# One exponential per graph with the true row maximum, and half of a running sum moved to VectorE in one pass

## The chip, the cores and the metric

The kernel runs on one core of a Trainium2 chip. A core has TensorE (PE, matmul into PSUM), VectorE (DVE), ScalarE (ACT), GpSimd (POOL) and SyncE (SP, which here issues all DMAs). The metric is the device time of one launch in microseconds (us), the median of several runs.

## The reference

`x` is 128 graphs of 128 nodes with 256 features, `adj` a 128x128 matrix per graph, all float32. A graph attention layer is followed by a mixture of eight three-layer networks; both have a layer norm before them and a residual around them.

```python
# graph layer, on h = layernorm(x)
Wh = einsum('bnd,df->bnf', h, W)
s1 = Wh @ a[:256, 0];  s2 = Wh @ a[256:, 0]
e = s1[:, :, None] + s2[:, None, :]
e = where(e > 0, e, 0.2 * e)
e = e + log(adj + 1e-6)
x = x + einsum('bij,bjf->bif', softmax(e, axis=-1), Wh)
# experts, on h = layernorm(x)
w = softmax(mean(h, axis=0) @ Wr + br)          # one weight per node and expert
h = relu(bn1(einsum('bfd,edh->bfeh', h, W1) + b1))
h = relu(bn2(einsum('bfeh,ehk->bfek', h, W2) + b2))
x = x + einsum('bfed,fe->bfd', einsum('bfeh,ehd->bfed', h, Wo) + bo, w)
```

The mean over the graphs, from which the gate `w` comes, needs every graph of the first layer.

## The kernel before

The work is cut into 32 groups (G) of four graphs (GB). It has two stages. The graph stage goes once over the groups and writes the result of each, `x1`, to a DRAM scratch. The expert stage goes over 32 tiles times 8 experts and is a chain of matmuls in split precision (a high and a low part of each operand, three matmuls for one). It starts when the graph stage has ended.

The graph stage is a software pipeline written by hand. Each engine has a `step(g, layer)` that does, in a fixed order, a part of the work of several groups: `ago(g, n)` is the group n steps back, `a` is one step back, `b` two, `t` three, `h` four, `nxt` one or two ahead. The engines meet through semaphores that count groups. `over_groups` unrolls six full steps (and two before them), runs a loop of 16 steps (layer 1: the weights w1 are loaded, combined in sums and split, with `wq_lo` on GpSimd in every second step and the four sums in the others), a loop of 8 steps (layer 2: w2 is split, `w_lo` on GpSimd in each), and unrolls the last four.

For a group the order of work is this:

- DVE takes statistics of x (`stats_1`, four `bn_stats`, L584, then `bn_aggr`, L598); GpSimd makes 1/sqrt of the variance with `pow` (`rstd_1`, L409); ACT normalises (`xn`, L514); PE transposes (L797); ACT copies (`xnT`, L571); PE multiplies with the weights (`project`, L745), which gives Wh, s1 in column D and s2 in column D+1; ACT copies (`wh`, L567).
- PE writes s2 of each graph into all rows of `ps_s` (L765). DVE takes its maximum over a row (`s2max`, L620). With it, in four operations of 128x4, it makes a bound of each row, the leaky value of s1 + max s2, and from that two biases (`neg_u` L623, `neg_m` L628, `exp_bias` L634 and L635). ACT makes two exponentials per graph from `ps_s`, one with slope 1 and one with slope 0.2 (L544, L546). DVE takes their maximum (`e_max`, L687), which is the exponential of the leaky value, and multiplies by adj + 1e-6 (`p_sb`, L694). DVE sums the rows (L701).
- PE transposes p (L757), ACT copies it (`pT`, L524), PE multiplies it by Wh (`ps_h`, L784), DVE divides and adds the residual (`x1`, L676). Its buffers are called h and w_bc in the profile, as they share memory with later tiles.
- DVE takes statistics of x1 (`stats_2` L592, L603), GpSimd stores the means (`mean_all`, L452) and makes 1/sqrt (`ve2` L453, `pow` L456). For the gate, the sum over all groups of x1 times its 1/sqrt runs along in `acc` (resb in the profile). One half, graphs 2 and 3 of the group, is scaled and added by GpSimd (`x1s_high`, L462, and L466). The other half is scaled by ACT (`x1s_low`, L531) and added by GpSimd (L444). The last two groups are added by `add_group` on DVE (L179), at the end.

Within DVE's step the four `stats_1` parts are placed between the dependent 128x4 operations, and the four `stats_2` parts between e_max, p and the row sum. SP's step loads x, stores x1, loads the residual and adj, and then the stage's weights, in that order, each behind a wait.

Of the kernel before, what the change touches and what calls it, by code (L numbers as in the profile page):

```python
# [20 lines left out]
ALU = mybir.AluOpType  # L21
# [17 lines left out]
def adj_ffn(nc, x, adj, gnn_w, gnn_a, wr, br, w1, b1, g1, be1, m1, v1, w2, b2, g2, be2, m2, v2, wo, bo, out):  # L39
# [17 lines left out]
    with ExitStack() as ctx:  # L57
# [127 lines left out]
        with ExitStack() as sa:  # L185
# [26 lines left out]
            s2max = sba("s2max", [P, GB])  # L212
            neg_u = sba("neg_u", [P, GB])
            neg_m = sba("neg_m", [P, GB])
            exp_bias = [sba(f"exp_bias{i}", [P, 2, GB]) for i in range(2)]
            e_sb = sba("e_sb", [P, 2, GB, N])
            e_max = sba("e_max", [P, GB, N])
# [7 lines left out]
            x1s_low = sba("x1s_low", [P, HB, D])  # L225
# [39 lines left out]
            s2max_done = sem("s2max_done", sa)  # L265
            neg_u_done = sem("neg_u_done", sa)
            neg_m_done = sem("neg_m_done", sa)
            bias_done = sem("bias_done", sa)
            e_max_done = sem("e_max_done", sa)
# [13 lines left out]
            x1s_low_done = sem("x1s_low_done", sa)  # L283
# [104 lines left out]
            def _(pool):  # L388
# [5 lines left out]
                nc.gpsimd.memset(acc[:, :, :], 0.0)  # L394
# [38 lines left out]
                def step(g, layer):  # L433
# [5 lines left out]
                    h = ago(g, 4)  # L439
                    if exists(h):  # L440

                        pool.wait_ge(x1s_low_done, num(h) + 1)
                        wait(pool, acc_low_done, num(h))
                        nc.gpsimd.tensor_tensor(acc[:, :HB, :], acc[:, :HB, :], x1s_low[:, :, :],  # L444
                                                ALU.add).then_inc(acc_low_done, 1)
                    t = ago(g, 3)
                    if exists(t) and not is_step(t, G - 1):
# [4 lines left out]
                        nc.gpsimd.tensor_tensor(mean_all[:, num(t), :], mv2[p][:, :, 0], ones_cols[:, :], ALU.mult)  # L452
# [46 lines left out]
            def _(act):  # L499
# [18 lines left out]
                def step(g, layer):  # L518
# [6 lines left out]
                    t = ago(g, 4)  # L525
                    if exists(t):

                        act.wait_ge(rstd2_done, num(t) + 1)
                        wait(act, acc_low_done, num(t))
                        for b4 in range(HB):  # L530
                            last = nc.scalar.activation(x1s_low[:, b4, :], x1[t[1]][:, b4, :], ACT.Copy,  # L531
                                                        scale=rstd_all[:, num(t), b4:b4 + 1])
                        last.then_inc(x1s_low_done, 1)
# [3 lines left out]
                    a = ago(g, 1)  # L537
                    if exists(a):
                        r = a[1]
                        act.wait_ge(bias_done, num(a) + 1)  # L540
                        wait(act, e_max_done, num(a))

                        for b4 in range(GB):
                            nc.scalar.activation(e_sb[:, 0, b4, :], ps_s[:, b4, :], ACT.Exp,  # L544
                                                 bias=exp_bias[r][:, 0, b4:b4 + 1])
                            last = nc.scalar.activation(e_sb[:, 1, b4, :], ps_s[:, b4, :], ACT.Exp,  # L546
                                                        bias=exp_bias[r][:, 1, b4:b4 + 1], scale=SLOPE)
                        last.then_inc(e_done, 1)
# [29 lines left out]
            def _(dve):  # L578
# [27 lines left out]
                def step(g, layer):  # L606
# [10 lines left out]
                    if exists(a):  # L617

                        dve.wait_ge(s2b_ready, num(a) + 1)
                        nc.vector.tensor_reduce(s2max[:, :], ps_s[:, :, :], AX_X, ALU.max).then_inc(s2max_done, 1)  # L620
                        stats_part(0)
                        dve.wait_ge(s2max_done, num(a) + 1)
                        nc.vector.scalar_tensor_tensor(out=neg_u[:, :], in0=s2max[:, :], scalar=-1.0,  # L623
                                                       in1=wh[r][:, :, D], op0=ALU.mult,
                                                       op1=ALU.subtract).then_inc(neg_u_done, 1)
                        stats_part(1)
                        dve.wait_ge(neg_u_done, num(a) + 1)
                        nc.vector.scalar_tensor_tensor(out=neg_m[:, :], in0=neg_u[:, :], scalar=SLOPE,  # L628
                                                       in1=neg_u[:, :], op0=ALU.mult,
                                                       op1=ALU.min).then_inc(neg_m_done, 1)  # L630
                        stats_part(2)
                        dve.wait_ge(neg_m_done, num(a) + 1)
                        wait(dve, e_done, num(a) - 1)
                        nc.vector.tensor_tensor(exp_bias[r][:, 0, :], wh[r][:, :, D], neg_m[:, :], ALU.add)  # L634
                        nc.vector.scalar_tensor_tensor(out=exp_bias[r][:, 1, :], in0=wh[r][:, :, D], scalar=SLOPE,  # L635
                                                       in1=neg_m[:, :], op0=ALU.mult,
                                                       op1=ALU.add).then_inc(bias_done, 1)
                        stats_part(3)
                    else:
                        for b4 in range(GB):  # L640
                            stats_part(b4)
                    if is_step(g, G - 1):
                        dve.wait_ge(rstd2_done, 1)
# [657 lines left out]
```

## Time and profile before

| | us |
|---|---|
| median of 3 runs (2500.14 to 2605.57) | 2500.86 |
| the profiled execution | 2498.69 |
| its span | 2496.9 |

| engine | busy us | share of the span |
|---|---|---|
| PE (matmul) | 2395.4 | 96% |
| DVE | 1758.3 | 70% |
| ACT | 1657.6 | 66% |
| POOL | 520.9 | 21% |

TensorE's granted clock is 0.992 of full speed in the mean. The page's chain that ended last is 84% TensorE, nearly all in the expert stage. In its 40 slices of the span, the first five to six show DVE at 9 tenths or more and the DMA engines at 5 to 6 tenths, and the others TensorE at 9 and the DMA engines at 0.

A duration in the profile includes what an instruction waits after it has been started. Instructions of one engine overlap by some 0.06 to 0.09 us, so the distance from one start to the next is a little less than the duration.

### The profile page before, as it was taken

Reading aid. Unit: us, or ns where it says so; the run is one execution under the profiler, and the core shown is the slowest. Engines: PE = TensorE matmul, PEld = TensorE weight load, DVE = VectorE, ACT = ScalarE, POOL = GpSimd, SP = SyncE. Lnnn points to the kernel's source line nnn. Section 1 sums busy time; section 2 is a strip of 40 time slices with the busy share of each in tenths; the row PEclk is TensorE's granted clock in tenths of the full one; section 3 lists DMA queues with packets and bytes.
Section 4 is the critical chain, followed back from the end, with each engine's and each line's share of the span. In section 5 each row is a group of like instructions: output and inputs, shape, how many; then the busy total and the mean of one; then the engine's idle time right before and its main releaser. Section 6 shows DMA issues by size and latency. Waiting matters only on the chain.

```text
span 2496.9 us, 45276 instructions
## 1 busy us (share of the span) xinstructions
PE 2395.4 (96%) x16304; PEld 2208.3 (88%) x16304; DVE 1758.3 (70%) x2512; ACT 1657.6 (66%) x2526; POOL 520.9 (21%) x548
## 2 busy tenths in 40 slices
PE   7877769999999999999999999999999999999999
PEld 6666658999999999999999999999999999999998
DVE  6999966666666666666666666666666666666665
ACT  6777746666666666666666666666666666666665
POOL 5888852111111100110111111111111101110110
PEclk9999989999999999999999999999999999999999
DMA  5666620000000000000000000000000000000000
GB/s 183 197 191 193 199 95 26 27 26 25 25 25 25 25 25 25 23 19 18 15 25 25 25 25 25 25 25 25 25 25 25 25 25 25 22 20 18 16 18 26
DMA packets 91178, 116.16 MB, mean 47 GB/s; under 512 B 4700, under 2 KB 78856, under 8 KB 91144
## 3 DMA queue, kind: packets, MB, share of 16 engines
q1 hardware_dynamic: 91144, 115.73, 14.4%
q8 instruction: 19, 0.31, 0.1%
q14 instruction: 15, 0.12, 0.0%
HBM read 82.16 MB, written 33.55 MB: 46 GB/s over the span
## 4 chain that ended last, share of the span: by engine, by line
PE 84%; DVE 1%; ACT 0%; issue 0%; ACTq 0%; DVEq 0%
PE ps_y L1201 29%; PE ps_wide L171 29%; PE ps_wide L1183 26%; PE ps_t L132 1%; DVE h_lo L1088 0%; PE ps_y L1249 0%; DVE h L1095 0%; DVE z L1081 0%; ACT h_hi L990 0%; DVE x1t L124 0%; DVE feat_sum L1121 0%; ACT v L995 0%; DVE resb L179 0%; DVE z L1071 0%; DVE h_lo L1103 0%
## 5 line engine op out<-in xcount | busy, mean ns | idle before, releaser
L995 ACT ACTIVATE v<-ps_wide,bn_cols 128x256 f32<-128x256 f32 x768 | 434.3, 565 | 398.8 <-PE ps_wide L1183 271.5
L1003 ACT ACTIVATE h<-ps_wide,bn_cols 128x512 f32<-128x512 f32 x512 | 399.1, 780 | 327.3 <-PE ps_wide L171 327.2
L1201 PE MATMUL ps_y<-wo_lo,h_hi 128*128 128x256 f32 x2048 | 578.8, 283 | 0.0
L1201 PE MATMUL ps_y<-wo_hi,h_hi 128*128 128x256 f32 x2048 | 577.1, 282 | 1.6 <-DVE h_lo L1103 1.6
L1201 PE MATMUL ps_y<-wo_hi,h_lo 128*128 128x256 f32 x2048 | 578.3, 282 | 0.0
L1183 PE MATMUL ps_wide<-xq_hi,wq_hi 128*128 128x256 f32 x1792 | 505.5, 282 | 15.4 <-PEq L185 9.9
L1183 PE MATMUL ps_wide<-xq_lo,wq_hi 128*128 128x256 f32 x1792 | 509.2, 284 | 0.0
L1183 PE MATMUL ps_wide<-xq_hi,wq_lo 128*128 128x256 f32 x1792 | 506.6, 283 | 0.0
L1103 DVE TENSOR_TENSOR h_lo<-h,h_hi 128x1024 fp32r<-128x1024 f32 x256 | 318.3, 1243 | 242.2 <-ACT h_hi L1009 242.2
L1081 DVE SCALAR_TENSOR_TENSOR z<-ps_wide,bn_cols,v 128x512 f32<-128x512 f32 x256 | 192.4, 752 | 318.1 <-PE ps_wide L1183 318.1
L171 PE MATMUL ps_wide<-h_hi,w_hi 128*128 128x512 f32 x1024 | 404.0, 395 | 2.1 <-DVE h_lo L1088 2.1
L171 PE MATMUL ps_wide<-h_lo,w_hi 128*128 128x512 f32 x1024 | 405.7, 396 | 0.0
L171 PE MATMUL ps_wide<-h_hi,w_lo 128*128 128x512 f32 x1024 | 405.6, 396 | 0.0
L973 POOL TENSOR_TENSOR resb<-resb,bias_out 128x1024 f32<-128x1024 f32 x32 | 84.2, 2633 | 1535.8 <-DMA resb<-x_scratch 1535.8
L1088 DVE SCALAR_TENSOR_TENSOR h_lo<-z,h_hi 128x1024 fp32r<-128x1024 f32 x256 | 315.8, 1233 | 117.8 <-ACT h_hi L990 117.7
L1201 PEld LDWEIGHTS ps_y<-wo_hi,h_hi 128*128 128x128 f32 x2048 | 386.5, 189 | 1.9 <-DVE h_lo L1103 1.8
L1201 PEld LDWEIGHTS ps_y<-wo_hi,h_lo 128*128 128x128 f32 x2048 | 387.3, 189 | 0.0
L1201 PEld LDWEIGHTS ps_y<-wo_lo,h_hi 128*128 128x128 f32 x2048 | 386.4, 189 | 0.0
L1183 PEld LDWEIGHTS ps_wide<-xq_hi,wq_hi 128*128 128x128 f32 x1792 | 340.6, 190 | 28.0 <-issue 10.7
L1183 PEld LDWEIGHTS ps_wide<-xq_hi,wq_lo 128*128 128x128 f32 x1792 | 337.9, 189 | 10.0
L1183 PEld LDWEIGHTS ps_wide<-xq_lo,wq_hi 128*128 128x128 f32 x1792 | 339.5, 189 | 0.0
L1095 DVE TENSOR_TENSOR h<-h,w_bc 128x1024 f32<-128x1024 f32 x256 | 313.3, 1224 | 7.8 <-ACT w_bc L1037 4.9
(136 smaller groups left out, 3270.7 us busy)
## 6 DMA issues: line engine op xcount, KB each, us to landing
x_sb<-in_x SPq DMA_DIRECT2D x32, 512.0 KB, 3.5
res<-in_x SPq DMA_DIRECT2D x32, 512.0 KB, 4.5
x1t<-x_scratch SPq DMA_DIRECT2D x32, 512.0 KB, 3.3
resb<-x_scratch SPq DMA_DIRECT2D x32, 512.0 KB, 3.3
out<-resb SPq DMA_DIRECT2D x32, 512.0 KB, 3.0
adj_sb<-in_adj SPq DMA_DIRECT2D x32, 256.0 KB, 3.9
x_scratch<-h SPq DMA_DIRECT2D x16, 512.0 KB, 3.5
x_scratch<-w_bc SPq DMA_DIRECT2D x16, 512.0 KB, 3.0
```

What stands on the lines that cost most here:

```text
L132: last = nc.tensor.transpose(ps_x[:, c, b4 * N:(b4 + 1) * N], x1t[:, b4, c * P:(c + 1) * P], ident[:, :])
L171: mm = nc.tensor.matmul(acc_ps, w[:, i, c, cols], s[:, c, :], start=start and n == 0, stop=stop and n == len(terms) - 1)
L973: nc.gpsimd.tensor_tensor(resb[:, :, :], resb[:, :, :], bias_out[:, None, :].to_broadcast([P, GB, D]), ALU.add).then_inc(resb_done, 1)
L995: nc.scalar.activation(v[:, slot, :], ps_l1[:, 0, 0:H], ACT.Identity, bias=bn_cols[:, 1, cols], scale=bn_cols[:, 0, cols]).then_inc(done, 1)
L1003: nc.scalar.activation(h2[:, m, :], ps_l2[:, m, :], ACT.Relu, bias=bn_cols[:, 3, cols], scale=bn_cols[:, 2, cols]).then_inc(r2_done, 1)
L1081: nc.vector.scalar_tensor_tensor(out=z[:, 0, :], in0=ps_l1[:, 1, :], scalar=bn_cols[:, 0, C * e:C * e + 1], in1=v[:, 0:2, :].rearrange("p ...
L1088: nc.vector.scalar_tensor_tensor(out=h1_lo[:, :, :], in0=z[:, :, :], scalar=0.0, in1=h1_hi[:, :, :].bitcast(F32), op0=ALU.max, op1=ALU.sub ...
L1095: nc.vector.tensor_tensor(h2w[:, :, :].rearrange("p c (b n) -> p (c b) n", n=N), h2[:, :, :].rearrange("p c (b n) -> p (c b) n", n=N), w_b ...
L1103: nc.vector.tensor_tensor(h2_lo[p][:, :, :], h2w[:, :, :], h2_hi[p][:, :, :].bitcast(F32), ALU.subtract).then_inc(lo2_done, 1)
L1183: mm = nc.tensor.matmul(out_ps, w[:, e, q, :], x[:, q, :], start=start and n == 0, stop=stop and n == len(terms) - 1, skip_group_check=True)
L1201: mm = nc.tensor.matmul(ps_y[:, b4, :], h[:, c, cols], w[:, e, c, :], start=(e == 0 and k == 0 and b4 % per_bank == 0), stop=(e == E - 1 a ...
```

## The change

The softmax of a group uses one exponential per graph. ACT adds s1 to `ps_s` (four times, `s_sb`), DVE takes the leaky value in one pass (`l_sb` = max(0.2 s, s)) and its negated row maximum (`neg_m`), ACT takes the exponential of `l_sb` with that bias (four times). s2max, the four 128x4 operations, four of the eight exponentials and `e_max` go. On ACT `normalise` now stands between the adds and the exponentials.

The half of the gate's sum that ACT scaled and GpSimd added is done by DVE, in two operations of 128x256 that scale and add at once. They stand in DVE's step behind the last `stats_1` part. The means are stored by ACT instead of GpSimd.

```diff
@@ gpsimd, step @@
-                    h = ago(g, 4)
-                    if exists(h):
-
-                        pool.wait_ge(x1s_low_done, num(h) + 1)
-                        wait(pool, acc_low_done, num(h))
-                        nc.gpsimd.tensor_tensor(acc[:, :HB, :], acc[:, :HB, :], x1s_low[:, :, :],
-                                                ALU.add).then_inc(acc_low_done, 1)
...
-                        nc.gpsimd.tensor_tensor(mean_all[:, num(t), :], mv2[p][:, :, 0], ones_cols[:, :], ALU.mult)
@@ scalar, step @@
-                    t = ago(g, 4)
-                    if exists(t):
-
-                        act.wait_ge(rstd2_done, num(t) + 1)
-                        wait(act, acc_low_done, num(t))
-                        for b4 in range(HB):
-                            last = nc.scalar.activation(x1s_low[:, b4, :], x1[t[1]][:, b4, :], ACT.Copy,
-                                                        scale=rstd_all[:, num(t), b4:b4 + 1])
-                        last.then_inc(x1s_low_done, 1)
+                    a = ago(g, 1)
+                    if exists(a):
+                        r = a[1]
+                        act.wait_ge(s2b_ready, num(a) + 1)
+                        wait(act, l_done, num(a))
+                        for b4 in range(GB):
+                            last = nc.scalar.activation(s_sb[:, b4, :], ps_s[:, b4, :], ACT.Identity,
+                                                        bias=wh[r][:, b4, D:D + 1])
+                        last.then_inc(s_done, 1)
+                    t = ago(g, 3)
+                    if exists(t) and not is_step(t, G - 1):
+                        act.wait_ge(stats2_done, num(t) + 1)
+                        nc.scalar.activation(mean_all[:, num(t), :], mv2[t[1]][:, :, 0],
+                                             ACT.Copy).then_inc(mean2_done, 1)
                     nxt = ago(g, -1)
                     if exists(nxt):
                         normalise(nxt)
-                    a = ago(g, 1)
                     if exists(a):
-                        r = a[1]
-                        act.wait_ge(bias_done, num(a) + 1)
-                        wait(act, e_max_done, num(a))
+                        act.wait_ge(neg_m_done, num(a) + 1)
+                        wait(act, p_done, num(a))
 
                         for b4 in range(GB):
-                            nc.scalar.activation(e_sb[:, 0, b4, :], ps_s[:, b4, :], ACT.Exp,
-                                                 bias=exp_bias[r][:, 0, b4:b4 + 1])
-                            last = nc.scalar.activation(e_sb[:, 1, b4, :], ps_s[:, b4, :], ACT.Exp,
-                                                        bias=exp_bias[r][:, 1, b4:b4 + 1], scale=SLOPE)
+                            last = nc.scalar.activation(e_sb[:, b4, :], l_sb[:, b4, :], ACT.Exp,
+                                                        bias=neg_m[:, b4:b4 + 1])
                         last.then_inc(e_done, 1)
@@ vector, step @@
-                        dve.wait_ge(s2b_ready, num(a) + 1)
-                        nc.vector.tensor_reduce(s2max[:, :], ps_s[:, :, :], AX_X, ALU.max).then_inc(s2max_done, 1)
                         stats_part(0)
...
                         stats_part(1)
...
+                        dve.wait_ge(s_done, num(a) + 1)
+                        wait(dve, e_done, num(a))
+                        nc.vector.scalar_tensor_tensor(out=l_sb[:, :, :], in0=s_sb[:, :, :], scalar=SLOPE,
+                                                       in1=s_sb[:, :, :], op0=ALU.mult,
+                                                       op1=ALU.max).then_inc(l_done, 1)
                         stats_part(2)
...
+                        dve.wait_ge(l_done, num(a) + 1)
+                        nc.vector.tensor_reduce(neg_m[:, :], l_sb[:, :, :], AX_X, ALU.max,
+                                                negate=True).then_inc(neg_m_done, 1)
                         stats_part(3)
...
-
+                    h = ago(g, 4)
+                    if exists(h) and not is_step(h, G - 2) and not is_step(h, G - 1):
+                        dve.wait_ge(rstd2_done, num(h) + 1)
+                        dve.wait_ge(acc_low_done, num(h) + 1)
+                        dve.wait_ge(mean2_done, num(h) + 1)
+                        for b4 in range(HB):
+                            last = nc.vector.scalar_tensor_tensor(out=acc[:, b4, :], in0=x1[h[1]][:, b4, :],
+                                                                  scalar=rstd_all[:, num(h), b4:b4 + 1],
+                                                                  in1=acc[:, b4, :], op0=ALU.mult, op1=ALU.add)
+                        last.then_inc(acc_low_done, 1)
...
-                        wait(dve, x1s_low_done, num(b) - 1)
...
                         dve.wait_ge(e_done, num(a) + 1)
-                        nc.vector.tensor_tensor(e_max[:, :, :], e_sb[:, 0, :, :], e_sb[:, 1, :, :],
-                                                ALU.max).then_inc(e_max_done, 1)
                         if with_stats:
                             stats_2(b, 0)
-                        dve.wait_ge(e_max_done, num(a) + 1)
                         dve.wait_ge(adj_loaded[r], 16 * (a[0] + 1))
                         wait(dve, pT_ready, num(a))
                         nc.vector.scalar_tensor_tensor(out=p_sb[:, :, :], in0=adj_sb[r][:, :, :], scalar=ADJ_EPS,
-                                                       in1=e_max[:, :, :], op0=ALU.add,
+                                                       in1=e_sb[:, :, :], op0=ALU.add,
                                                        op1=ALU.mult).then_inc(p_done, 1)
@@ tensor, step @@
                         pe.wait_ge(wh_copied, num(a) + 1)
-                        wait(pe, e_done, num(a))
-                        wait(pe, s2max_done, num(a))
+                        wait(pe, s_done, num(a))
```

## Rows read from the trace of the kernel before

**Rows 1.** Busy time by stretch: length, each engine's busy us, clock, DMA share, GB/s

```profile
74.00:239.00 165.00, 128.86 (x704) 108.16 (x704) 161.19 (x465) 126.96 (x281) 146.15 (x201) 0.98 0.61 191
352.70:2496.90 2144.20, 2127.85 (x14865) 1984.13 (x14865) 1440.26 (x1573) 1403.53 (x1960) 245.25 (x168) 1.00 0.07 24
```

**Rows 2.** DVE in order of time, L694: start us, duration us, engine, line, operation

```profile
53.29 1.42 DVE L694 SCALAR_TENSOR_TENSOR p_sb<-adj_sb,e_max 128x512 f32<-128x512 f32 x1
62.84 1.42 DVE L694 SCALAR_TENSOR_TENSOR p_sb<-adj_sb,e_max 128x512 f32<-128x512 f32 x1
...
185.22 1.57 DVE L694 SCALAR_TENSOR_TENSOR p_sb<-adj_sb,e_max 128x512 f32<-128x512 f32 x1
...
205.79 1.57 DVE L694 SCALAR_TENSOR_TENSOR p_sb<-adj_sb,e_max 128x512 f32<-128x512 f32 x1
```

**Rows 3.** DVE in order of time, one period of the second loop

```profile
268.15 1.42 DVE L694 SCALAR_TENSOR_TENSOR p_sb<-adj_sb,e_max 128x512 f32<-128x512 f32 x1
...
271.21 0.69 DVE L620 TENSOR_REDUCE s2max<-ps_s 128x4 f32<-128x512 f32 x1
...
272.56 1.01 DVE L628 SCALAR_TENSOR_TENSOR neg_m<-neg_u 128x4 f32<-128x4 f32 x1
...
273.83 0.97 DVE L634 TENSOR_TENSOR exp_bias<-wh,neg_m 128x4 f32<-128x4 f32 x1
274.72 0.15 DVE L635 SCALAR_TENSOR_TENSOR exp_bias<-wh,neg_m 128x4 f32<-128x4 f32 x1
...
275.33 0.35 DVE L598 BATCH_NORM_AGGREGATE mv<-st 128x2 f32<-128x6 f32 x4
...
277.44 0.68 DVE L687 TENSOR_TENSOR e_max<-e_sb 128x512 f32<-128x512 f32 x1
...
278.38 1.42 DVE L694 SCALAR_TENSOR_TENSOR p_sb<-adj_sb,e_max 128x512 f32<-128x512 f32 x1
```

**Rows 4.** DVE and GpSimd in order of time, at the tail of the stage

```profile
317.71 0.67 DVE L694 SCALAR_TENSOR_TENSOR p_sb<-adj_sb,e_max 128x512 f32<-128x512 f32 x1
317.74 1.51 POOL L456 TENSOR_TENSOR rstd_all<-ve,minus_half 128x4 f32<-128x4 f32 x1
```

**Rows 5.** GpSimd in order of time, the same period as rows 3

```profile
271.15 1.04 POOL L462 TENSOR_TENSOR x1s_high<-h,rstd_all 128x512 f32<-128x512 f32 x1 [0.18 <-POOL rstd_all L456]
272.27 1.28 POOL L466 TENSOR_TENSOR resb<-resb,x1s_high 128x512 f32<-128x512 f32 x1
273.50 1.27 POOL L489 TENSOR_TENSOR w_lo<-w_stage,w_hi 128x512 f32 x1
...
277.46 1.79 POOL L444 TENSOR_TENSOR resb<-resb,x1s_low 128x512 f32<-128x512 f32 x1
...
279.81 0.20 POOL L453 TENSOR_TENSOR ve<-mv,eps_cols 128x4 f32<-128x4 f32 x1
280.18 1.02 POOL L456 TENSOR_TENSOR rstd_all<-ve,minus_half 128x4 f32 x1 [0.17 <-POOL ve L453]
```

**Rows 6.** Groups by line, first 352 us: shapes, count, busy us, mean ns, idle before

```profile
L179 DVE SCALAR_TENSOR_TENSOR resb<-h,rstd_all,resb 128x256 f32<-128x256 f32 x4 | 1.6, 472 | 0.0
...
L514 ACT ACTIVATE xn<-x_sb,nb,rstd 128x256 f32<-128x256 f32 x128 | 66.0, 588 | 0.0
```

**Rows 7.** TensorE and ACT in order of time, the same period as rows 3

```profile
270.12 1.06 PE L765 MATMUL ps_s<-ident,wh 128*128 128x128 f32 x8
...
274.90 0.37 ACT L544 ACTIVATE e_sb<-ps_s,exp_bias 128x128 f32<-128x128 f32 x1 [0.92 <-DVE exp_bias L635]
275.17 0.36 ACT L546 ACTIVATE e_sb<-ps_s,exp_bias 128x128 f32<-128x128 f32 x1
```

**Rows 8.** GpSimd in order of time, first loop

```profile
190.72 2.09 POOL L484 TENSOR_TENSOR wq_lo<-w_stage,wq_hi 128x896 f32 x1
```

**Rows 9.** SP's x load in the first loop, and its time to landing (190 to 200 us)

```profile
194.52 0.45 SPq L332 DMA_DIRECT2D x_sb<-in_x  x1
...
x_sb<-in_x SPq DMA_DIRECT2D x1, 512.0 KB, 4.6
```

More of the change, by code:

```diff
@@ L211, in adj_ffn @@
             wh = [sba(f"wh{i}", [P, GB, D + 2]) for i in range(2)]
-            s2max = sba("s2max", [P, GB])
-            neg_u = sba("neg_u", [P, GB])
             neg_m = sba("neg_m", [P, GB])
-            exp_bias = [sba(f"exp_bias{i}", [P, 2, GB]) for i in range(2)]
-            e_sb = sba("e_sb", [P, 2, GB, N])
-            e_max = sba("e_max", [P, GB, N])
+            s_sb = sba("s_sb", [P, GB, N])
+            l_sb = sba("l_sb", [P, GB, N])
+            e_sb = sba("e_sb", [P, GB, N])
             p_sb = sba("p_sb", [P, GB, N])
@@ L224, in adj_ffn @@
             ve2 = sba("ve2", [P, GB])
-            x1s_low = sba("x1s_low", [P, HB, D])
             x1s_high = sba("x1s_high", [P, HB, D])
@@ L264, in adj_ffn @@
             s2b_ready = sem("s2b_ready", sa)
-            s2max_done = sem("s2max_done", sa)
-            neg_u_done = sem("neg_u_done", sa)
+            s_done = sem("s_done", sa)
+            l_done = sem("l_done", sa)
             neg_m_done = sem("neg_m_done", sa)
-            bias_done = sem("bias_done", sa)
-            e_max_done = sem("e_max_done", sa)
+            mean2_done = sem("mean2_done", sa)
             e_done = sem("e_done", sa)
@@ L282, in adj_ffn @@
             ve2_done = sem("ve2_done", sa)
-            x1s_low_done = sem("x1s_low_done", sa)
             x1s_high_done = sem("x1s_high_done", sa)
@@ L393, in _ @@
                 nc.gpsimd.memset(minus_one[:, :], -1.0)
-                nc.gpsimd.memset(acc[:, :, :], 0.0)
+                nc.gpsimd.memset(acc[:, :, :], 0.0).then_inc(acc_low_done, 1)
                 pool.wait_ge(bn_step, 1)
@@ L617, in step @@
                     if exists(a):
-                        dve.wait_ge(s2b_ready, num(a) + 1)
-                        nc.vector.tensor_reduce(s2max[:, :], ps_s[:, :, :], AX_X, ALU.max).then_inc(s2max_done, 1)
                         stats_part(0)
[L622 to L625, printed above, removed]
                         stats_part(1)
[L627 to L630, printed above, removed]
-                        stats_part(2)
[L632 to L637, printed above, removed]
+                        dve.wait_ge(s_done, num(a) + 1)
[3 more added lines that the diff above has]
+                                                       op1=ALU.max).then_inc(l_done, 1)
+                        stats_part(2)
+                        dve.wait_ge(l_done, num(a) + 1)
+                        nc.vector.tensor_reduce(neg_m[:, :], l_sb[:, :, :], AX_X, ALU.max,
+                                                negate=True).then_inc(neg_m_done, 1)
                         stats_part(3)
@@ L643, in step @@
                         dve.wait_ge(rstd2_done, 1)
+                        dve.wait_ge(mean2_done, 1)
                         tile_normalise(dve, 0, range(HB))
@@ L717, in _ @@
                 last.then_inc(last_stats_done, 1)
-                dve.wait_ge(acc_low_done, G - 2)
+                dve.wait_ge(acc_low_done, G - 1)
                 dve.wait_ge(acc_high_done, G - 2)
```

## The prediction

> **What bounds the kernel now.** I first read busy time by stretch [rows 1]. From 352.7 us to the end TensorE is busy 2127.85 of 2144.20 us, and the diff changes no instruction there. The first 352.7 us, 14% of the span, are the graph stage. In its long middle the vector engine (DVE) is busy 161.19 of 165.00 us, TensorE 128.86 and ScalarE (ACT) 126.96. So the stage goes at DVE's pace, and the change can win or lose only there.
>
> Next I read the ends of DVE's probability product (L694, "p"), one per group of four graphs [rows 2]. A period is the time from one p end to the next. It is 9.55 us in the unrolled start (54.71 to 64.26). In the first loop, which also prepares w1, two groups take 20.57 us (186.79 to 207.36), 10.29 each. In the second loop, which prepares w2, it is 10.23 us (269.57 to 279.80) [rows 3]. The 32 groups are 3 early ones while the pipeline fills, 3 unrolled ones at the full period, 16 with the first loop's work, 7 with the second's, 3 at the tail.
>
> Third, DVE in order of time in the second loop [rows 3]. It hardly idles, but part of its "busy" time is waiting: neg_m on 128x4 takes 1.01 us and exp_bias (L634) 0.97, where the next exp_bias (L635), as small, takes 0.15; p takes 1.42, and 0.67 elsewhere [rows 4]. GpSimd's rows [rows 5] say why. neg_m ends at 273.57, where L466 ends (273.55); exp_bias at 274.80, where w_lo ends (274.77); p runs its last 0.55 us after L444 (277.46+1.79 = 279.25). The DVE operations that stretch read two tensors in SBUF; the reduction of PSUM does not stretch. The reverse holds too: L444 starts 0.02 behind e_max and takes 1.79 us, 0.5 more than L466 of the same size. So a two-input DVE operation and a GpSimd operation shut each other out, and the first to start runs to its end. Lost per period: 0.86+0.83+0.75 = 2.44 us; own work 10.23-2.44 = 7.79 us.
>
> **What the edits cost on DVE** (start to start, about 0.07 us under the duration). Removed: s2max 0.61, four 128x4 operations at 0.07, e_max 0.61 [rows 3]: 1.5 us. Added: the leaky maximum l, 128x512 with two SBUF inputs like e_max, 0.60; the negated row maximum, a reduction like s2max, 0.60; two 128x256 accumulate steps, for which L179 takes 472 ns each [rows 6], 0.81 for the two. Sum 2.0. Own work rises by 0.5 us to 8.3. GpSimd loses L444 and mean_all; ACT loses two scalings and four exponentials and gets four 128x128 adds (s_sb) and a 128x4 copy of the means. That copy, the accumulate steps' waits for rstd2 and mean2 and TensorE's wait for s_done instead of e_done ask for results a period old: they cost nothing while they stay that old.
>
> **Where the new chain waits.** Put 0 at a p end. TensorE's ps_s is complete at 270.12+1.06-269.57 = 1.61 [rows 7]. Before, DVE's s2max began there. Now ACT's four adds stand between. The trace has no such add. Below: the exponentials on the same 128x128 of PSUM, 0.37 us, 0.27 start to start [rows 7], 1.15 for four. Above: xn, twice the size from SBUF, 588 ns [rows 6], about 2.06 for four. I take 1.15, the row of the same shape and source. So s_sb is there at 2.85; DVE has ended its two statistics at 2.35 and idles 0.5. Behind the waiting l stand two more statistics, the row maximum, the accumulate steps and the aggregates, for which GpSimd waits, then ACT. l runs to 3.51, a statistic of 0.34 fills, the row maximum starts at 3.78, another statistic follows, the accumulate steps run from 4.71 to 5.52, the reciprocal takes 0.1, and the first aggregate, A, starts at 5.65. From A to p's start it was 278.38-275.33 = 3.05; without e_max 2.44; p ends at A+3.11. A period without any lock: 8.77 us.
>
> ACT is hidden: xn from 2.9 to 5.0, then four exponentials, whose bias (row maximum) is there at 4.5. They read SBUF now: 1.15 us by [rows 7], at most 2.06 by xn, so done by 6.2 to 7.1. DVE asks for them at A+2.11 = 7.8; the slack is at least 0.7, and with it gone each further 0.1 us costs 3 us over the groups. The Trainium skill ("VectorE: DVE Perf Modes", the section on the TRN2 errata) gives ScalarE 224 fixed cycles from SBUF against 172 from PSUM, at 1.2 GHz an estimate of 0.04 us more per exponential; by that figure too the slack holds.
>
> **Locks after.** GpSimd's operation behind its first pow chain starts at A+2.13 (277.46-275.33). That was L444; now it is ve2, with the second pow 0.37 later [rows 5]: A+2.50. p starts at A+2.44, just ahead. Where a pow meets a p that is just ahead [rows 4], it takes 1.51 us and ends 1.54 behind p's start: here A+3.98. Then come x1s_high and L466 (a gap of 0.18, 1.12 to the next start, 1.28 [rows 5]), so L466 ends at A+6.56, 3.45 behind the p end. l wants to start at 2.85 and so ends at 3.45+0.55 = 4.00: a stall of 0.49.
>
> Second loop: w_lo (1.27 us) follows l to 5.2, when the accumulate steps start anyway. Period 8.77+0.49 = 9.25, before 10.23: 7 x -0.98 = -6.9 us.
> First loop: wq_lo (2.09 us [rows 8]) runs from 3.95 to 6.04 and stalls the first accumulate step by 0.7: 9.97. In the other half of the groups four small sums on GpSimd stand in that place; their price is between nothing and that 0.7, I take 0.4: 9.65. Mean 9.81, before 10.29: 16 x -0.48 = -7.7 us.
> Start: three groups at 9.25 instead of 9.55, -0.9; three early ones, which meet no lock before, pay the extra work, 3 x 0.5 = +1.5. Tail: nothing, as TensorE and ACT latency set it.
> x loads: in the first loop SP issues an x load at 194.52, 7.7 behind the p end, and it lands 4.6 later [rows 9], at 12.3. The statistics want it at 11.05+2.25 = 13.3 before, at 9.97+1.57 = 11.5 after. It is late by 0.8, of which DVE's idle 0.5 takes most: 8 times, +1 us together (0 to 6).
> Sum: -6.9-7.7+0.6+1 = -13.0 us on the profiled execution's 2498.69 (span 2496.9): 2485.7. The median of the runs shown, 2500.86, stands 2.2 above that execution: 2488.
>
> **Rivals.**
> Slower: the second pow gets in ahead of p. The margin is 0.06 us. Whether a two-input operation is held while a pow computes no row shows. If it is, p ends at A+3.52+0.55 = A+4.07 instead of A+3.11, L466 ends 2.36 behind it, wq_lo runs to 4.4, l ends at 4.95, and with 2.14 from there to A the period is 11.16 (10.0 in the other half); second loop 10.36. That is 16 x +0.3, 7 x +0.13 and +2 at the start: +8 us, 2509. It decides from the point where p starts later than A+2.50. The Trainium skill ("SBUF — State Buffer", Who interferes with whom) says that whoever issues first gets the shared pair "for the whole instruction"; for L466 and w_lo the rows agree, for a pow no row of this trace can show it.
> Lighter locks: pow gets in ahead and holds nothing while it computes. L466 then ends at A+6.10, 2.99 behind p, l is hardly stalled, the second loop runs at 8.8, the first at 9.35: -10-15-1 = -26 us, 2475. For it: 128x4 is read at once. Against: pow itself waits for p [rows 4].
> Dear adds: s_sb costs like xn, s_done is at 3.7, l ends at 4.45 instead of 4.0: 26 x +0.45 = +12 on my sum, 2500, no change. Against: half the columns of xn.
>
> **Chances.** My forecast 0.50 (its own range 2482 to 2495), lighter locks 0.20, pow ahead and holding 0.17, dear adds 0.13. The range takes in all but the slower rival: 2472 to 2504. A step of 2%, about what a measurement of this kernel can tell from no change, is 50 us, or 1.6 us per group. No case reaches it; 0.02 to each side for what I have not seen, 0.96 within.
>
> **What would show it.** The first L1183 near 340 us instead of 352.7; p (L694) at 0.67 instead of 1.42; DVE idle about 0.5 before l, released by ACT's s_sb; l near 1.1 with its end 0.55 behind L466's; an accumulate step stretched behind wq_lo; the second pow (L456) at 1.5 instead of 1.02. p at 1.5 would be the slower rival; pow at 1.02 with p at 0.67 the lighter one; four adds over 1.6 us the last. I am wrong as a whole if most of DVE's idle time stands behind ACT's exponentials or an x load: then DVE isn't the pace any more.

## The result and the profile after

| | before | after |
|---|---|---|
| median of the runs, us | 2500.5 | 2531.6 |
| profiled execution, us | 2498.69 | 2529.41 |
| its span, us | 2496.9 | 2527.6 |

The changed kernel takes 1.0126 of the time before (95% interval 1.0111 to 1.0141), 31 us more. One of the four runs before, at 2605.57 us, was in a slower state and is left out of this ratio. Forecast were 2488 us, 13 less, in a range of 2472 to 2504. The time lies outside the range and on the other side of "before".

Busy time by stretch, after (length, then PE, PEld, DVE, ACT and POOL busy, clock, DMA share, GB/s). It answers to [rows 1]:

```profile
74.00:239.00 165.00, 122.59 (x641) 102.32 (x639) 120.87 (x397) 105.97 (x241) 105.76 (x154) 0.96 0.53 169
383.50:2527.60 2144.10, 2127.68 (x14865) 1984.43 (x14865) 1440.14 (x1573) 1403.65 (x1960) 246.43 (x168) 1.00 0.07 24
```

The expert stage is what it was: 2127.68 of 2144.10 us, 2127.85 of 2144.20 before. The graph stage ends at 383.4 instead of 352.7, and that is the whole loss. In its middle DVE is busy 120.87 of 165.00 us and was busy 161.19. TensorE and ACT fell too. The stage is longer and no engine is full, so the engines are waiting for each other.

The ends of p (L694 before, L680 after), read as in [rows 2], say where the time came from:

| stretch, by the groups that end in it | before | after | forecast change | change |
|---|---|---|---|---|
| start to the 6th | 73.9 | 80.8 | +0.6 | +7.0 |
| 7th to 22nd (w1 prepared) | 165.1 | 182.0 | -7.7 | +16.9 |
| 23rd to 29th (w2 prepared) | 71.4 | 78.6 | -6.9 | +7.2 |
| 30th to 32nd | 27.5 | 27.9 | 0 | +0.4 |

Every period at full pace is about 1 us longer. In the last two stretches it is 11.38 and 11.23 us in the mean, where 9.81 and 9.25 were forecast. What do the engines wait for? The longest waits of the first 390 us, after (engine, line, releaser: us in total, times, longest):

```profile
POOL ve L400 <- DVE mv L586: 123.4, 32, 6.4
ACT mean_all L524 <- DVE mv L591: 106.4, 31, 3.9
DVE st L580 <- ACT e_sb L534: 57.0, 28, 2.3
...
DVE st L572 <- DMA x_sb<-in_x: 24.7, 28, 5.7
DVE l_sb L611 <- ACT s_sb L518: 24.1, 25, 3.6
```

DVE, which set the pace, now waits 57.0 us for ACT's exponentials, 2.0 us in each period. And ACT waits 106.4 us at one small instruction, the new copy of the means, for DVE. GpSimd's 123.4 us cost nothing by themselves, as it has little to do. One period of the second loop, after, in order of time: DVE, then ACT, then PE.

```profile
283.97 0.68 DVE L680 SCALAR_TENSOR_TENSOR p_sb<-adj_sb,e_sb 128x512 f32<-128x512 f32 x1
...
289.67 0.67 DVE L616 TENSOR_REDUCE neg_m<-l_sb 128x4 f32<-128x512 f32 x1
...
291.73 0.35 DVE L591 BATCH_NORM_AGGREGATE mv<-st 128x2 f32<-128x6 f32 x4
291.99 1.63 DVE L665 SCALAR_TENSOR_TENSOR w_bc<-ps_th,rinv,res 128x256 f32<-128x256 f32 x4
...
295.66 0.43 DVE L580 BATCH_NORM_STATS2 st<-w_bc 128x6 f32<-128x256 f32 x1 [2.04 <-ACT e_sb L534]
296.00 0.73 DVE L680 SCALAR_TENSOR_TENSOR p_sb<-adj_sb,e_sb 128x512 f32<-128x512 f32 x1
...
299.64 0.69 DVE L611 SCALAR_TENSOR_TENSOR l_sb<-s_sb 128x512 f32<-128x512 f32 x1 [0.43 <-ACT s_sb L518]
...
302.64 0.35 DVE L591 BATCH_NORM_AGGREGATE mv<-st 128x2 f32<-128x6 f32 x4
```

```profile
292.21 0.21 ACT L524 ACTIVATE mean_all<-mv 128x4 f32 x1 [3.51 <-DVE mv L591]
292.38 2.07 ACT L501 ACTIVATE xn<-x_sb,nb,rstd 128x256 f32<-128x256 f32 x4
294.36 1.26 ACT L534 ACTIVATE e_sb<-l_sb,neg_m 128x128 f32<-128x128 f32 x4
...
298.38 1.14 ACT L518 ACTIVATE s_sb<-ps_s,wh 128x128 f32<-128x128 f32 x4
```

```profile
296.79 0.66 PE L743 MATMUL ps_pT<-ident,p_sb 128*128 128x128 f32 x4 [1.18 <-DVE p_sb L680]
297.28 1.06 PE L750 MATMUL ps_s<-ident,wh 128*128 128x128 f32 x8
```

Follow the starts. DVE aggregates the statistics of x1 at 291.73. The copy of the means starts 0.13 behind its end (292.21-292.08). Only then xn (2.07), whose inputs are a step old, and then the exponentials (1.26), whose bias was there at 289.67+0.67 = 290.34, 4 us before they start. DVE, at 295.66, gets the exponentials, makes p, TensorE transposes it and writes ps_s, ACT adds s1 (1.14), DVE makes l, and the rest of its step leads to the same aggregate at 302.64. This is a closed ring through all three engines, 302.64-291.73 = 10.91 us long, and none of its parts lies beside another.

Some periods are longer still, 12.1 us, every third in the second loop. These are PE's rows of one of them, and behind the dots the last two of a period of the usual length (10.8 us):

```profile
282.48 1.09 PE L782 MATMUL ps_th<-ident,xn 128*128 128x128 f32 x8 [1.97 <-ACT xn L501]
284.70 1.11 PE L743 MATMUL ps_pT<-ident,p_sb 128*128 128x128 f32 x4 [1.13 <-DVE p_sb L680]
285.61 1.91 PE L750 MATMUL ps_s<-ident,wh 128*128 128x128 f32 x8
...
307.75 0.66 PE L743 MATMUL ps_pT<-ident,p_sb 128*128 128x128 f32 x4 [1.13 <-DVE p_sb L680]
308.24 1.06 PE L750 MATMUL ps_s<-ident,wh 128*128 128x128 f32 x8
```

The windows from 284 to 288 and from 296 to 300:

```profile
284.00:288.00 4.00, 3.30 (x14) 3.21 (x15) 2.98 (x8) 2.89 (x6) 2.92 (x3) 0.57 0.95 312
296.00:300.00 4.00, 3.21 (x21) 2.99 (x22) 3.42 (x9) 3.52 (x8) 3.01 (x3) 1.00 0.97 346
```

From 284 to 288 TensorE's granted clock is 0.57, near the lower of its levels (1.2 of 2.4 GHz), and ps_s takes 1.91 us instead of 1.06. In a ring without slack these 0.85 us, and 0.45 of ps_pT (1.11 for 0.66), appear nearly whole in the period. About eight periods have this, each some 1.2 us longer: by this estimate 9 of the 31 us. No run isolates that part. What makes the clock fall just there is open: TensorE had idled 1.97 and 1.13 us before, but ahead of the last two rows it idled 1.98 and 1.13 us, and ps_s takes 1.06.

### The profile page after: what moved, and what is told of

The parts are those of the page before. It is cut to its first block, busy times and chain, and to the rows that moved or that the text cites. A ratio compares the mean times of both kernels' runs of the same rounds, so it can differ in the third digit from the quotient of the medians.

```text
span 2527.6 us, 45081 instructions
## 1 busy us (share of the span) xinstructions
PE 2404.7 (95%) x16304; PEld 2216.9 (88%) x16304; DVE 1711.2 (68%) x2444; ACT 1639.1 (65%) x2497; POOL 463.9 (18%) x487
## 4 chain that ended last, share of the span: by engine, by line
PE 83%; DVE 1%; ACT 0%; issue 0%; ACTq 0%; DVEq 0%
PE ps_y L1186 29%; PE ps_wide L171 28%; PE ps_wide L1168 25%; PE ps_t L132 1%; DVE h_lo L1073 0%; PE ps_y L1234 0%; DVE h L1080 0%; DVE z L1066 0%; ACT h_hi L975 0%; DVE x1t L124 0%; DVE feat_sum L1106 0%; ACT v L980 0%; DVE resb L179 0%; DVE z L1056 0%; DVE h_lo L1088 0%
```

## The experiments

Theory: the copy of the means asks for an aggregate of the same step, not for one a period old, and everything behind it in ACT's queue waits with it. Rivals: the softmax half costs time by itself (a longer chain), or the accumulate half does, or the locks between DVE and GpSimd did not ease.

### 1. The copy behind the exponentials

```diff
 # scalar, step
-                    t = ago(g, 3)
-                    if exists(t) and not is_step(t, G - 1):
-                        act.wait_ge(stats2_done, num(t) + 1)
-                        nc.scalar.activation(mean_all[:, num(t), :], ...)
                     nxt = ago(g, -1)
                     if exists(nxt): normalise(nxt)
                     ...                          # the four exponentials
+                    t = ago(g, 3)
+                    if exists(t) and not is_step(t, G - 1):
+                        act.wait_ge(stats2_done, num(t) + 1)
+                        nc.scalar.activation(mean_all[:, num(t), :], ...)
```

> The change, with one thing moved: ACT's copy of the means (128x4) stands behind the four exponentials instead of ahead of xn. Theory A: in the changed kernel that copy waits for aggregate_2 of the same step, which DVE does late in its step, so xn and the exponentials start only then and DVE idles some 2.1 us for e_done in each period. Then this kernel comes to the time of the prediction's walk, 2480 to 2495 us, with no idle time of DVE behind the exponentials and periods near 9.3 (second loop) and 9.8 us (first). Theory B: the new chain adds, leaky maximum, row maximum, exponentials is itself too long for a period. Then it stays within 5 us of the changed kernel's 2531.

Measured 2492.8 us, 0.9974 (0.9964 to 0.9983) of the time before. One instruction of 0.2 us, moved behind xn and the exponentials, gives 39 us. The waits of its first 350 us:

```profile
DVE l_sb L611 <- ACT s_sb L518: 33.3, 32, 2.3
...
DVE st L572 <- DMA x_sb<-in_x: 17.0, 5, 6.1
...
ACT mean_all L535 <- DVE mv L591: 15.1, 28, 1.2
```

DVE's wait for the exponentials is gone, and so is ACT's long one. What is left is DVE's wait before l, 1.0 us each time. The second loop's period is 9.9 us and the first's 10.3 in the mean, both longer than the expectation had them (9.3 and 9.8).

### 2. The means on GpSimd again

```diff
 # gpsimd, step, ahead of ve2
+                        nc.gpsimd.tensor_tensor(mean_all[:, num(t), :], mv2[p][:, :, 0], ones_cols[:, :],
+                                                ALU.mult).then_inc(mean2_done, 1)
 # scalar, step: the copy is gone
```

> The change, with the means stored by GpSimd again, as in the kernel before (ahead of ve2). Theory A: the wait for aggregate_2 leaves ACT, so DVE's idle time behind the exponentials goes, as in the run with the copy moved; GpSimd's chain gets 0.2 us longer, so L466 ends later and l stalls more: 2485 to 2500 us, 0 to 8 above that run. Theory B: within 5 us of 2531.

2484.2 us, 0.9939 (0.9922 to 0.9955). That is 8.6 us less than experiment 1, though GpSimd does more; the expectation had it 0 to 8 us above. Experiments 9 to 12 are about this difference.

### 3. The copy alone, put into the kernel before

```diff
 # before.py: mean_all leaves GpSimd; scalar, step, ahead of normalise(nxt)
+                    t = ago(g, 3)
+                    if exists(t) and not is_step(t, G - 1):
+                        act.wait_ge(stats2_done, num(t) + 1)
+                        nc.scalar.activation(mean_all[:, num(t), :], ...)
```

> The kernel before, with the copy of the means alone moved from GpSimd to ACT, to the place that the change gives it (ahead of xn). Theory A: xn and the eight exponentials now start behind aggregate_2 (275.95 in the period of rows 3), 2.0 + 2.0 us later e_done is there at 280.2 where DVE asked for it at 277.44: about +2.7 us per period, 26 periods, +60 to +75 us, 2560 to 2575. Theory B: the copy costs nothing, 2495 to 2505.

2584.6 us, 1.0339 (1.0322 to 1.0356): 84 us more, and a period of 13.53 us nearly throughout. The direction is as expected, the size above it. From its trace:

```profile
ACT mean_all L537 <- DVE mv L608: 91.6, 27, 3.5
...
287.33 1.45 DVE L693 TENSOR_TENSOR e_max<-e_sb 128x512 f32<-128x512 f32 x1 [2.91 <-ACT e_sb L551]
...
291.41 1.92 PE L771 MATMUL ps_s<-ident,wh 128*128 128x128 f32 x8
...
293.37 0.69 DVE L625 TENSOR_REDUCE s2max<-ps_s 128x4 f32<-128x512 f32 x1 [1.33 <-PE ps_s L771]
...
74.00:239.00 165.00, 120.42 (x541) 104.30 (x542) 115.84 (x354) 96.98 (x226) 108.56 (x139) 0.81 0.46 150
```

DVE waits 2.91 us for the exponentials, of which there are eight to a group here. What the expectation left out is that s2max then waits 1.33 us for ps_s, which takes 1.92 us (1.06 before [rows 7]), as TensorE's granted clock is 0.58 from 290 to 292 us; it is 0.81 over the long middle, 0.98 before [rows 1]. How much of the 84 us is the clock's no run isolates. Neither half of the change is in this kernel, so the copy is enough by itself to make it slower.

### 4 and 5. Each half alone

Experiment 4 has the softmax of the change. The low half of the sum is scaled by ACT (now behind the adds of s1) and added by GpSimd, and the means are GpSimd's. Experiment 5 is the kernel before with the accumulate steps of the change, and nothing else.

```diff
 # experiment 5, on before.py
 # gpsimd and scalar, step: x1s_low and its addition are gone
 # vector, step, behind stats_part(3)
+                    h = ago(g, 4)
+                    if exists(h) and not is_step(h, G - 2) and not is_step(h, G - 1):
+                        dve.wait_ge(rstd2_done, num(h) + 1)
+                        dve.wait_ge(acc_low_done, num(h) + 1)
+                        for b4 in range(HB):
+                            last = nc.vector.scalar_tensor_tensor(out=acc[:, b4, :], ...)
+                        last.then_inc(acc_low_done, 1)
 # experiment 4, on after.py, takes these lines away and puts back
+                            last = nc.scalar.activation(x1s_low[:, b4, :], x1[t[1]][:, b4, :], ACT.Copy, ...)
+                        nc.gpsimd.tensor_tensor(acc[:, :HB, :], acc[:, :HB, :], x1s_low[:, :, :], ALU.add)
```

> Half of the change: the softmax by one exponential. The other half is undone: ACT scales and GpSimd adds the low half of the sum, behind s_sb on ACT, and GpSimd stores the means. Theory A: DVE's own work is 7.79-1.5+1.2 = 7.5 us and 0.5 idle; p is stalled by L444 again (0.75), l by L466 (0.5 or more): about 9.2 to 9.6 us per period, 2480 to 2500. Theory B (the chain is too long): above 2515.

> The other half of the change alone, on the kernel before: the low half of the sum by two DVE operations, softmax with two exponentials as before, means stored by GpSimd. Theory A (each half pays by itself, and only the place of the copy on ACT costs): p is free of L444 (0.67 instead of 1.42), own work 7.79+0.81 = 8.6, neg_m and exp_bias still stall behind L466 and the weight operations: 9.9 us per period in both loops, 2488 to 2500. Theory B (DVE being the bound, 0.8 us more work on it costs more than the lock gives back): 2505 to 2525.

Softmax alone: 2493.4 us, 0.9973 (0.9963 to 0.9983). Sum alone: 2494.2 us, 0.9975 (0.9966 to 0.9985). Each half is a small gain, 7 and 6 us, and both together without the fresh copy (experiment 2) gain 16. So two of the rivals fall: neither half costs time. Each gains less per period than its expectation had: 10.1 and 10.0 us in the two loops in experiment 4 (9.2 to 9.6 expected), 10.2 and 10.0 in experiment 5 (9.9 expected).

### 6. The copy where it was, but of means one step older

```diff
 # scalar, step
-                    t = ago(g, 3)
-                    if exists(t) and not is_step(t, G - 1):
+                    t = ago(g, 4)
+                    if exists(t):
                         act.wait_ge(stats2_done, num(t) + 1)
 # and one copy for group G - 2 behind the loop
```

> The change with the copy of the means left at its place on ACT, ahead of xn, but of the group one step older, whose statistics are a whole period old. Theory A: what costs is only how fresh the copied result is; with an old one ACT doesn't wait, 0.15 us of ACT work, and the time is that of the runs with the copy moved: 2480 to 2495, ACT idle ahead of mean_all near 0. Theory B: it is the order of ACT's work or the copy itself: 2525 to 2535.

2493.6 us, 0.9976 (0.9966 to 0.9985), the same as experiment 1. Its group of the copy, beside that of after (busy us and mean ns, then idle before it with the releaser):

```profile
L524 ACT ACTIVATE mean_all<-mv 128x4 f32 (+1 forms) x30 | 6.6, 221 | 0.0
```

```profile
L524 ACT ACTIVATE mean_all<-mv 128x4 f32 (+1 forms) x31 | 6.4, 206 | 106.4 <-DVE mv L591 106.4
```

The instruction, its engine, its place and its cost are those of after. Only the age of what it reads differs, and 106.4 us of idle time turn to nothing. So neither the place by itself nor ACT's 0.2 us of work costs the time. It costs because the result is fresh and the urgent work stands behind the wait for it; experiment 1 takes away the second, this one the first, and each gives 38 or 39 us (here 2531.6-2493.6).

### 7 and 8. Filling DVE's wait before l

In experiments 1, 2 and 6 DVE idles for s_sb while two statistics of x stand behind l. Experiment 7 is experiment 2 with all four ahead of it. Experiment 8 also puts the accumulate steps behind the aggregates.

```diff
 # vector, step
                         stats_part(1)
+                        stats_part(2)
+                        stats_part(3)
                         dve.wait_ge(s_done, num(a) + 1)
                         ...                      # l_sb
-                        stats_part(2)
                         ...                      # neg_m
-                        stats_part(3)
```

> The change with the means on GpSimd, and all four statistics of the next group ahead of the leaky maximum instead of two. In the run with the means on GpSimd, DVE idles 0.6 us ahead of l and l then waits for L466's counterpart until 3.43 behind the p end. Theory A: statistics fill that time, the period of the second loop falls from 9.34 to 8.8 to 9.0, 2468 to 2478. Theory B: the ring p, transposes, adds, maximum is the bound and not DVE's work: no gain, 2482 to 2488.

> As the run with four statistics ahead, and the two accumulate steps behind the aggregates instead of ahead of them, so that GpSimd gets its statistics 0.8 us earlier and the accumulate steps stand behind w_lo. Theory A: the lock on w_lo and wq_lo goes from the accumulate steps, but GpSimd's later operations come earlier and meet l instead: within 6 us of the run before it. Theory B (the locks only sum up what GpSimd has to do): the same or 5 to 10 us faster.

Experiment 7: 2473.4 us, 0.9896 (0.9879 to 0.9912), 27 us below the kernel before, 58 below the changed one and 11 below experiment 2; the second loop's period is 9.1 us (8.8 to 9.0 expected). Experiment 8: 2476.7 us, 0.9902 (0.9886 to 0.9919). The place of the accumulate steps makes no difference that these intervals show. In experiment 7's trace DVE goes from the statistics into l with no idle time:

```profile
268.56 1.39 DVE L569 BATCH_NORM_STATS2 st<-x_sb 128x6 f32<-128x256 f32 x4
269.98 1.08 DVE L610 SCALAR_TENSOR_TENSOR l_sb<-s_sb 128x512 f32<-128x512 f32 x1
```

### 9 to 12. Who gets in first, l or the weight split

Experiments 1 and 2 differ in an order behind the p of each group. In experiment 1 GpSimd's w_lo starts 2.72 us behind the p end (265.33) and ahead of l:

```profile
268.05 1.28 POOL L476 TENSOR_TENSOR w_lo<-w_stage,w_hi 128x512 f32 x1
...
268.24 1.63 DVE L611 SCALAR_TENSOR_TENSOR l_sb<-s_sb 128x512 f32<-128x512 f32 x1 [0.67 <-ACT s_sb L518]
```

In experiment 2 the copy of the means stands ahead of the second pow, which so starts behind p and takes 1.42 us instead of 1.01 (rows in the last section). w_lo then starts 3.39 us behind the p end (266.65), and behind l:

```profile
269.47 1.16 DVE L608 SCALAR_TENSOR_TENSOR l_sb<-s_sb 128x512 f32<-128x512 f32 x1 [0.59 <-ACT s_sb L520]
...
270.04 1.73 POOL L478 TENSOR_TENSOR w_lo<-w_stage,w_hi 128x512 f32 x1
```

Theory: this order is the difference of 8.6 us. The test is to keep experiment 1 and make w_lo and wq_lo wait for l.

```diff
 # gpsimd, step, ahead of wq_lo and ahead of w_lo
+                        pool.wait_ge(l_done, num(g))          # experiments 9 and 10
+                        pool.wait_ge(l_done, num(g) + 1)      # experiments 11 and 12
 # experiments 10 and 12 also have all four statistics ahead of l, as in 7
```

> The run with the copy moved behind the exponentials, and GpSimd's w_lo and wq_lo each wait until the leaky maximum l of the same step is done. Nothing else differs. Theory A: in that run w_lo and wq_lo start just ahead of l (by 0.2 us) and hold it 0.95 and 1.8 us, and this order, not GpSimd's amount of work, makes its loops 9.9 and 10.4 us; with l first, l takes 0.7, w_lo costs the accumulate steps nothing to 0.4 and wq_lo 0.7 to 1.1: 2475 to 2485. Theory B: the lock is only passed on from l to the accumulate steps: 2490 to 2495.

> As the run before it, with all four statistics ahead of l. If both gains stand, 2465 to 2474, at or below the fastest run so far (2473.4); if the accumulate steps, now 0.7 us nearer to l, meet the whole of wq_lo, 2474 to 2480.

> The run with the copy moved behind the exponentials, with the wait of GpSimd's w_lo and wq_lo on l one step later than in the two runs before, where it named the l of one step back, which had long been done, so that nothing changed its place. Theory A: in the run with the copy moved w_lo and wq_lo start 0.2 us ahead of l and hold it 0.95 and 1.8 us; with l first, l takes 0.7, w_lo fits between l and the accumulate steps, wq_lo holds these by 0.8: second loop 8.9 to 9.1 instead of 9.9, the half of the first loop with wq_lo 9.7 to 9.9 instead of 10.7: 2476 to 2482. Theory B: the lock is only passed on from l to the accumulate steps: 2489 to 2495.

> As the run before it, with all four statistics ahead of l. The accumulate steps are then 0.7 us nearer to l and meet w_lo (0.5 us) and wq_lo (1.3 us): second loop 8.8 to 9.1, first loop's wq_lo half 9.6 to 9.9: 2466 to 2474, at or a little below the fastest run so far (2473.4). If the lock is only passed on, 2474 to 2479.

| experiment | us | ratio to before (95%) |
|---|---|---|
| 9: 1 + waits for the earlier l | 2493.6 | 0.9975 (0.9964 to 0.9987) |
| 10: 9 + statistics ahead | 2477.8 | 0.9908 (0.9892 to 0.9925) |
| 11: 1 + waits for the next l | 2478.4 | 0.9911 (0.9893 to 0.9929) |
| 12: 11 + statistics ahead | 2473.7 | 0.9886 (0.9869 to 0.9904) |

Experiment 9 tested nothing. The count that it waits for belongs to the l of a step earlier, and w_lo still got in first, at 268.24 ahead of l at 268.43:

```profile
268.24 1.27 POOL L478 TENSOR_TENSOR w_lo<-w_stage,w_hi 128x512 f32 x1
...
268.43 1.63 DVE L613 SCALAR_TENSOR_TENSOR l_sb<-s_sb 128x512 f32<-128x512 f32 x1 [0.68 <-ACT s_sb L520]
```

Experiment 10 is therefore experiment 1 with the statistics ahead, and they gain 15 us there, less than was expected of both remedies together (2465 to 2474 us). Experiment 11 has the order that was meant:

```profile
267.34 0.69 DVE L613 SCALAR_TENSOR_TENSOR l_sb<-s_sb 128x512 f32<-128x512 f32 x1 [0.58 <-ACT s_sb L520]
...
268.24 1.28 POOL L478 TENSOR_TENSOR w_lo<-w_stage,w_hi 128x512 f32 x1 [0.92 <-DVE l_sb L613]
...
269.21 0.98 DVE L638 SCALAR_TENSOR_TENSOR resb<-w_bc,rstd_all,resb 128x256 f32<-128x256 f32 x2
```

l takes 0.69 instead of 1.63, and w_lo runs beside the statistics and the row maximum, which it doesn't hold; 14 us below experiment 1 by the order alone. That is more than the 8.6 us in question, since in experiment 2 l still takes 1.16 us: L455, the addition ahead of w_lo, holds it. So the order is enough to explain the difference; that it is the whole of it is not shown. Both remedies together (12) give 19 us over experiment 1, not 15 and 14, and so what experiment 7 gives. The fastest kernels of the study are 7 and 12, and their intervals overlap.

## Why the prediction was wrong

**What bounds the kernel, the removed and the added work: held.** The expert stage is unchanged. The new operations cost what was said, after:

```profile
L611 DVE SCALAR_TENSOR_TENSOR l_sb<-s_sb 128x512 f32<-128x512 f32 x32 | 22.5, 703 | 24.6 <-ACT s_sb L518 24.1
L518 ACT ACTIVATE s_sb<-ps_s,wh 128x128 f32<-128x128 f32 x128 | 36.3, 367 | 11.8 <-PE ps_s L750 11.8
L534 ACT ACTIVATE e_sb<-l_sb,neg_m 128x128 f32<-128x128 f32 x128 | 40.5, 387 | 0.0
L636 DVE SCALAR_TENSOR_TENSOR resb<-h,rstd_all,resb 128x256 f32<-128x256 f32 x30 | 13.0, 475 | 0.0
```

The four adds take 1.14 us (forecast 1.15), an accumulate step 475 ns (472), the four exponentials 1.26 us (between 1.15 and 2.06). The rival of dear adds is out.

**The step that failed** is the sentence that the copy of the means, with the waits of the accumulate steps and of TensorE, asks "for results a period old: they cost nothing while they stay that old". For the accumulate steps it is so: they have no idle time in the row above. For the copy it is not. In ACT's step it waits for `stats2_done` of `ago(g, 3)`. DVE makes that count with `aggregate_2(t)`, whose `t` is `ago(g, 3)` as well: the same step, and late in it. The copy had been put in one sentence with two waits that are old, and was not looked up. The kernel before had this reader on GpSimd, where only ve2 and the chain of the gate's sum stand behind it. Now xn and the exponentials do.

**"ACT is hidden" fell with it.** Its exponentials were to be done by 6.2 to 7.1 us behind a p end. In the period shown, one of those at the lower clock, p had ended at 283.97+0.68 = 284.65, and they were done at 294.36+1.26 = 295.62: 11.0 us behind it. In the period before they were done 9.9 us behind (283.59-273.68). The prediction's own test of its failure, DVE's idle time behind ACT's exponentials, is the line of 57.0 us.

**x loads late: in the right direction, too small.** DVE waits for them 28 times, 24.7 us together; before 3 times, 11.1 us. SP's load waits until xn has freed the buffer, so a late ACT makes late loads. In experiment 1 it is 5 times.

**The locks: right in direction, in another order.** p takes 743 ns in the mean, where it took 1.42 us in the second loop before [rows 3]. In the ring of after that brings little. In experiments 1 and 6, where the failed step is undone, the whole comes to 2492.8 and 2493.6 us, 5 above the 2488 forecast and within the forecast's own range of 2482 to 2495. That is in part luck, as the pieces of the sum don't come out in experiment 1. Its second pow gets in ahead of p and holds nothing, which is the rival of lighter locks and not the forecast: A is at 262.02, and L466's counterpart (L453) ends at 266.82+1.27 = 268.09, A+6.07, where that rival has A+6.10 (rows in the last section). But the rival's 2475 us doesn't come either, since w_lo then gets in ahead of l, which neither had: l stalls 0.94 us (1.63 less 0.69), and the second loop's period is 9.9 us (forecast 9.25, rival 8.8). The 16 groups of the first loop gain 1 us, where 7.7 was forecast, and the start gains 2.4, where +0.6 was forecast.

In experiment 2 the order is the one of the forecast, the pow just behind p, because GpSimd stores the means there, which the forecast had taken off it. There the pieces come out: l stalls 0.47 us (1.16 less 0.69; forecast 0.49), and the periods are 9.83 and 9.34 us in the mean (forecast 9.81 and 9.25). The steps on the locks stand; the forecast put p 0.2 us too early (A+2.44; 264.65-262.02 = 2.63 in experiment 1) and the pow right (A+2.50; 264.51-262.02 = 2.49), and that decided the order.

**The slower rival** (2509, a pow ahead of p that holds it) is not what happened. In experiment 1 the pow is ahead of p, and holds nothing. That rival, and all the others, took the age of the waits as given.

## What to carry to other kernels

In a hand-written pipeline, look up for each moved wait in which step, and where in that step, its releaser runs; "old enough" is a property of each wait, and an engine's queue makes everything behind it as late as it is. An instruction of 0.2 us cost 38 us here, and 84 in the kernel before; one step more of distance, or a place behind the urgent work, took that cost away. When a bound engine waits for a chain, move independent work ahead of the wait, and where two engines shut each other out, let the less urgent operation start behind the one that the chain needs.

## What the runs showed of the hardware

**A pow on 128x4 on GpSimd does not hold a two-input operation of DVE.** Experiment 1, GpSimd then DVE:

```profile
264.51 1.01 POOL L443 TENSOR_TENSOR rstd_all<-ve,minus_half 128x4 f32 x1 [0.18 <-POOL ve L440]
...
266.82 1.27 POOL L453 TENSOR_TENSOR resb<-resb,x1s_high 128x512 f32<-128x512 f32 x1
...
262.02 0.34 DVE L586 BATCH_NORM_AGGREGATE mv<-st 128x2 f32<-128x6 f32 x4
...
264.65 0.68 DVE L680 SCALAR_TENSOR_TENSOR p_sb<-adj_sb,e_sb 128x512 f32<-128x512 f32 x1
```

p started 0.14 us into a pow of 1.01 us and took 0.68, as if alone. The same holds for the 25 p of that run that meet a pow: they start 0.10 to 0.26 us into it and take 0.67 or 0.68. What happens to one that starts earlier in a pow no run shows. The other way round the pow is held. Experiment 2, DVE then GpSimd:

```profile
265.97 0.68 DVE L677 SCALAR_TENSOR_TENSOR p_sb<-adj_sb,e_sb 128x512 f32<-128x512 f32 x1
...
266.10 1.42 POOL L445 TENSOR_TENSOR rstd_all<-ve,minus_half 128x4 f32 x1 [0.17 <-POOL ve L442]
```

With operations of 128x512 on both engines the first holds the other to its end, as w_lo and l show. The Trainium skill ("SBUF — State Buffer", Who interferes with whom) has the lock last "for the whole instruction". For w_lo and l the traces agree; for the pow on 128x4 the measurement differs, and it decides.

**Exponentials from SBUF cost little more than adds from PSUM of the same size.** Four take 1.26 and 1.14 us, and one 387 and 367 ns in the mean. From start to start that is (1.26-0.39)/3 = 0.29 and (1.14-0.37)/3 = 0.26 us.

**TensorE's clock falls in this stage, and the price depends on who waits.** Its granted clock over the long middle is 0.98 before [rows 1], 0.96 after and 0.81 in experiment 3. But it is 0.92 in experiment 1, which is faster than all three:

```profile
74.00:239.00 165.00, 140.00 (x705) 115.56 (x704) 145.18 (x432) 121.34 (x266) 115.47 (x170) 0.92 0.62 192
```

In after and experiment 3 the slow matmuls of ps_s (1.91 for 1.06 us) lie on the chain that every engine waits for, and a period at the lower clock is 1.2 us longer in after (12.1 against 10.9). In the second loop of experiment 1 such a period is 10.13 us long against 9.9: l, which w_lo holds in the usual period, ends only 0.2 us later there.
